# Latent attention in one function: the token choice moved into the first two quads, four banks in the opening, key blocks on ScalarE

## The chip, the cores and the metric

The kernel runs on the 8 cores of one Trainium2 chip. Two cores work on each of the four batch rows; up to the last stages both cores of a pair do the same work on the same data. The metric is the device time of the slowest core, in microseconds (us). TensorE (PE in the profile, PEld for its weight loads), VectorE (DVE), ScalarE (ACT), GpSimd (POOL) and SyncE (SP, which only issues DMAs here) run side by side, each in the order of its own program, and meet at semaphores. PSUM has 8 banks, called 0 to 7 here.

## What is computed

The program is a chain of nine sublayers on `x` of 4 x 512 x 128. The change is in the third, the latent attention (16 heads, 512 tokens per core):

```python
nq  = rms(x @ w_cq);  ckv = rms(x @ w_ckv)          # the latents, 96 and 32 wide
q   = [nq @ w_dq_nope | rope(nq @ w_dq_rope)]       # 96 per head
gate = softmax((x @ w_gate).mean(over tokens))      # 3 numbers
k1  = [ckv @ w_dk_nope | rope(x @ w_krope) / 16]    # the rope part is shared by all heads
v1  = ckv @ w_dv
idx = sort(top_k(x @ w_imp, 32));  sel = x[idx]     # the token choice
ks  = [.. | rope(sel @ w_selk)];  vs = sel @ w_selv
kw  = [.. | rope(x @ w_wink)];    vw = x @ w_winv
out = g0 * attn(q,k1,v1,causal) + g1 * attn(q,ks,vs) + g2 * attn(q,kw,vw,causal)
```

`x` is the layer-normed input, and `out @ w_proj` is added to the residual.

## The kernel before

`mla_prepare` and `mla_heads` are two blocks, one after the other; no engine begins the second before all have ended the first.

`mla_prepare` (from 166.2 to 196.1 us of the span) norms and turns `x` into `YT`, and projects it: importances (bank 2), both latents (bank 1), gates, the shared rope key (banks 0 and 4). ScalarE squares, takes roots and scales the latents and copies them turned to `NCT` (L1304); then four `v1` tiles (L1262, L1310). VectorE ranks the tokens: for each of four tiles of 128 importances it counts the larger ones and the equal ones ahead (`rank`, L1337 to L1345), each instruction waiting for the one before. Who has fewer than 32 ahead is kept (L1374); TensorE counts the kept ones ahead of each (L1268, L1271); VectorE writes four one-hot tiles (L1381). GpSimd ropes the shared key (L1396 to L1404), and VectorE and ScalarE spread it to the four heads of `K1B` (L1388, L1314).

`mla_heads` goes through eight **quads**: four heads each, in turn against the latent keys (even quads) and the window keys (odd quads). For each quad TensorE makes

- a first pass in bfloat16, the **maxima**: eleven items (L1546, masked by L1548), each reduced by VectorE into `NM` (L1824), of which the **turn** item (L1554) makes the operand `AUG` that subtracts the maxima;
- the scores in float32 (L1591) into banks 0 to 3, in three units; ScalarE exponentiates a unit (L1734), GpSimd cuts its diagonal (L1901) and adds up denominators (L1916);
- values and denominators (L1608, L1627, L1619) into banks 4 and 5.

Everything else is an **item** too: a matmul or some into one of the two ring banks 6 and 7, used in turn, and one engine that takes it out. TensorE may fill an item only when the one two places before has been taken. The items stand in the list `OPENING` (before the first quad) and in eight **gaps** between the score parts of each quad (`gaps_of`), which the engines all follow. Quad n carries the maxima of quad n + 1, and the `q`, latent or `win` (window key) products of the next group of heads. `pick` multiplies `Y` by the one-hot tiles (the chosen tokens), `ks` makes their keys (L1522; VectorE ropes them in L1787 to L1796 and lays them out as block-diagonal `KS_blocks` in L1802), `vs` their values; `pick_scores` (L1562), an exponential (L1767), `scale_picked` (L1856 to L1860), `turn_picked` (L1567) and `picked` (L1571) are the attention to the chosen tokens, whose result GpSimd joins (L1933).

For the bfloat16 pass, q and keys are cast into a stage (L1691, L1697, L1725) and moved by SyncE: 4 DMAs of 32 KB for a latent, 12 for q or win (L1480, L1488). The maxima of head j wait for its own 3 of the 12. GpSimd's `rope(k)` (L1894, L1895) goes before each cast. `keep_warm` (L452) is TensorE work that nothing uses.

Of the kernel before, what the change touches and what calls it, by code (L numbers as in the profile page):

```python
# [26 lines left out]
ALU = mybir.AluOpType  # L27
# [1132 lines left out]
def gaps_of(n):  # L1160
# [17 lines left out]
OPENING = [("q", 0, 0), ("q", 0, 1), ("q", 0, 2), ("latent", 0), ("pick",), ("ks", 0), ("window_values", 0),  # L1178
           ("window_values", 1), ("win", 0, 0), ("win", 0, 1), ("win", 0, 2)] + maxima(0)
QUAD_GAPS = [gaps_of(n) for n in range(len(QUADS))]  # L1180
ITEMS = OPENING + [item for gaps in QUAD_GAPS for gap in gaps for item in gap]
ITEM_AT = {item: n for n, item in enumerate(ITEMS)}


def by_vector(item):

    return item[0] in ("max", "ks", "vs", "pick_scores") or item[0] in ("q", "win") and item[2] < 2
# [20 lines left out]
def mla_prepare(nc, m, mw):  # L1208

    rope_in, rope_sin = [m.Q[:, n, :] for n in (0, 1)], [m.Q[:, n, :] for n in (2, 3)]  # L1210
    with ExitStack() as ctx:
        s, used = sems(nc, ctx, "mpre", LN_SEMS + "chain latent squares means roots rroots normed turned laid "
                       "krope gate_sum gates_in gate_mean gmax gexp gates v1 imp before_sum "
                       "kept onehot v1_read ones_laid rope_in rope_parts k_ready k_copied weights")
        with nc.Block() as block:
            @block.sync
            def _(sp):

                sp.dma_start(m.mw[:, 0:2, :], mw[0:2].rearrange("g p c -> p g c")
                             ).then_inc(s["weights"], 16)  # L1220
                sp.wait_ge(s["weights"], 16)
                clear_stale(sp, m)

            @block.tensor
            def _(pe):
                ln_tensor(pe, m, s, 0)

                pe.wait_ge(s["ln_yt"], 1)
                pe.matmul(m.ps[2][:], m.w["m_imp"], m.YT[:], start=True, stop=True).then_inc(s["imp"], 1)
                cq = W_AT["m_cq"][0]  # L1230
                for t in range(NT):
                    pe.matmul(m.ps[1][:, t * P:(t + 1) * P], m.YT[:, t * P:(t + 1) * P],
                              m.w_all[:, cq:cq + P], start=True, stop=True).then_inc(s["latent"], 1)
# [1542 lines left out]
```

## Time and profile before

| | us |
|---|---|
| median of 3 runs (659.04 to 659.38) | 659.19 |
| the profiled execution | 658.0 |
| its span, core 2, the slowest | 656.3 |
| spans of the eight cores | 650.5 to 656.3 |
| latent attention in that span | 166.2 to 410 |

TensorE is busy for 539.2 us (82% of the span), VectorE 373.9, ScalarE 285.2, GpSimd 153.8. A timeline row gives start and duration, in brackets the idle time ahead and what ended it; consecutive alike instructions are merged into one row with a count, and a float32 matmul shows as two passes. [...]

### The profile page before, as it was taken

Reading aid. Unit: us, or ns where it says so; the run is one execution under the profiler, and the core shown is the slowest. Engines: PE = TensorE matmul, PEld = TensorE weight load, DVE = VectorE, ACT = ScalarE, POOL = GpSimd, SP = SyncE. Lnnn points to the kernel's source line nnn. Section 1 sums busy time; section 2 is a strip of 40 time slices with the busy share of each in tenths; the row PEclk is TensorE's granted clock in tenths of the full one; section 3 lists DMA queues with packets and bytes.
Section 4 is the critical chain, followed back from the end, with each engine's and each line's share of the span. In section 5 each row is a group of like instructions: output and inputs, shape, how many; then the busy total and the mean of one; then the engine's idle time right before and its main releaser. Section 6 shows DMA issues by size and latency. Waiting matters only on the chain. (4 is left out here: it accounts for less than half of the span.)

```text
span 656.3 us, 11556 instructions; the slowest of 8 cores (650.5 to 656.3 us)
## 1 busy us (share of the span) xinstructions
PE 539.2 (82%) x4377; PEld 329.6 (50%) x4377; DVE 373.9 (57%) x931; ACT 285.2 (43%) x542; POOL 153.8 (23%) x134
## 2 busy tenths in 40 slices
PE   6887678889767999899899899568988967499973
PEld 3775445456442354354354356344545636367662
DVE  3667686454475537556556462767644257744456
ACT  2312677663434144154244232277766253054521
POOL 3034001200043063674584572400120000000000
PEclk9995899999679699899899899689999977599997
DMA  8400000000201210210010000000000000300000
GB/s 251 148 2 1 0 1 2 1 0 1 81 0 34 65 29 7 63 26 15 20 28 17 15 2 1 1 0 2 2 1 0 1 0 1 117 1 1 1 1 8
DMA packets 7512, 15.59 MB, mean 24 GB/s; under 512 B 1953, under 2 KB 6433, under 8 KB 7202
## 3 DMA queue, kind: packets, MB, share of 16 engines
q1 hardware_dynamic: 7458, 14.86, 7.7%
q8 instruction: 35, 0.57, 0.4%
q14 instruction: 19, 0.16, 0.1%
HBM read 11.05 MB, written 0.13 MB: 17 GB/s over the span
## 5 line engine op out<-in xcount | busy, mean ns | idle before, releaser
L1824 DVE TENSOR_REDUCE NM<-bank 128x1 bf16<-128x512 f32 (+3 forms) x88 | 54.7, 642 | 33.5 <-PE bank L1548 32.8
L911 DVE TENSOR_REDUCE Qp<-bank 128x1 bf16<-128x128 f32 (+3 forms) x128 | 55.1, 483 | 26.8 <-PE bank L488 26.3
L811 ACT ACTIVATE big<-bank 128x512 f32<-128x512 f32 (+1 forms) x96 | 47.5, 529 | 8.4 <-PE bank L497 7.7
L1734 ACT ACTIVATE probs<-bank 128x1024 f32<-128x1024 f32 x32 | 31.0, 1022 | 25.8 <-PE bank L1591 25.8
L486 PE MATMUL bank<-Q,QB 128*128 128x128 bf16 (+3 forms) x128 | 34.7, 318 | 6.3 <-DVE Qp L911 4.6
L495 PE MATMUL bank<-QB,Q 128*128 128x512 bf16 (+3 forms) x128 | 32.3, 305 | 7.1 <-ACT big L811 7.0
L426 POOL COPY A<-g16b 128x512 f32<-128x512 f32 x9 | 5.5, 610 | 137.5 <-DVE g16b L420 137.5
L1901 POOL TENSOR_SCALAR_AFFINE_SELECT probs<-probs 128x512 f32<-128x512 f32 x24 | 14.8, 634 | 71.7 <-ACT probs L1734 71.7
L452 PE MATMUL bank<-X,tables_sb 128*128 128x128 f32 x180 | 26.8, 315 | 4.7 <-PEq L628 1.8
L452 PEld LDWEIGHTS bank<-X,tables_sb 128*128 128x128 f32 x180 | 25.7, 227 | 6.5 <-issue 6.2
L446 ACT ACT_TABLE_LOAD x17 | 21.8, 1283 | 15.7 <-PEq L161 9.7
L488 PE MATMUL bank<-maskqkb,identb 128*128 128x128 bf16 x128 | 27.8, 229 | 0.0
L1699 ACT CAST AUG<-bank 128x512 bf16<-128x512 f32 x8 | 4.7, 585 | 53.2 <-PE bank L1554 53.2
L1591 PE MATMUL bank<-Q 32*128 32x512 f32 (+3 forms) x256 | 27.3, 559 | 0.2 <-ACT probs L1734 0.2
L1048 ACT ACTIVATE big<-bank 128x512 f32<-128x512 f32 x30 | 16.7, 596 | 24.4 <-PE bank L998 24.4
L1546 PE MATMUL bank<-K1B,QB 96*128 96x512 bf16 (+3 forms) x64 | 17.3, 332 | 10.4 <-DVE NM L1824 8.4
L497 PE MATMUL bank<-maskkqb,identb 128*128 128x128 bf16 x128 | 24.9, 222 | 0.0
L495 PEld LDWEIGHTS bank<-QB,Q 128*128 128x128 bf16 x128 | 12.6, 99 | 23.8 <-issue 14.7
L1916 POOL TENSOR_TENSOR den_sum<-probs 128x1536 f32<-128x1536 f32 x7 | 24.0, 3433 | 0.6
L2385 PE MATMUL bank<-probs,PT 128*64 128x128 f32 (+1 forms) x128 | 22.6, 329 | 1.2 <-DVE probs L2487 0.6
L1548 PE MATMUL bank<-maskqkb,identb 128*128 128x128 bf16 (+2 forms) x88 | 22.6, 256 | 0.0
L2388 PE MATMUL bank<-probs,big 128*64 128x128 f32 (+1 forms) x128 | 22.4, 329 | 0.0
(443 smaller groups left out, 1339.5 us busy)
## 6 DMA issues: line engine op xcount, KB each, us to landing
weights_sb<-weights SPq DMA_DIRECT2D x1, 4942.0 KB, 23.0
big<-s_weights SPq DMA_DIRECT2D x1, 1856.0 KB, 8.2
QB<-Kp SPq DMA_DIRECT2D x48, 32.0 KB, 1.9
KWB<-Kp SPq DMA_DIRECT2D x48, 32.0 KB, 1.8
big<-m_weights SPq DMA_DIRECT2D x1, 1280.0 KB, 5.8
big<-m_weights SPq DMA_DIRECT2D x2, 640.0 KB, 4.5
tables_sb<-tables SPq DMA_DIRECT2D x1, 665.0 KB, 8.3
K1B<-Kp SPq DMA_DIRECT2D x16, 32.0 KB, 1.9
```

The costliest lines, as they stand in the source:

```text
L452: pe.matmul(bank[:, 0:P], m.ident, m.X[:, 0, :], start=True, stop=True)
L486: pe.matmul(bank[:, 0:(i + 1) * P], q[:, i * P:(i + 1) * P], k[:, 0:(i + 1) * P], start=True, stop=False, skip_group_check=True)
L488: pe.matmul(bank[:, i * P:(i + 1) * P], m.identb[:], m.mask_qk[:], start=False, stop=True, skip_group_check=True).then_inc(done, 1)
L495: pe.matmul(bank[:, at:at + WIDTH[kt]], k[:, kt * P:(kt + 1) * P], q[:, kt * P:SEQ], start=(n == 0), stop=False, skip_group_check=True)
L497: mm = pe.matmul(bank[:, at:at + P], m.identb[:], m.mask_kq[:], start=False, stop=True, skip_group_check=True)
L811: act.activation(probs[:, n % 6, UNIT_AT[u]:UNIT_AT[u] + unit_cols(u)], m.ps[2 + (3 * n + u) % 2][:, 0:unit_cols(u)], ACT.Exp, scale=scale ...
L911: dve.tensor_reduce(q_parts[:, 8 * (n // 2) + 2 * i + n % 2, MAX_COL:MAX_COL + 1], max_bank(m, 4 * n + i)[:, 0:(i + 1) * P], AX.X, ALU.max ...
L1548: mm = pe.matmul(tiles[:, :, i * P:cols], m.identb[:], m.mask_qk[:].unsqueeze(1).to_broadcast([P, len(heads), P]), start=False, stop=True, ...
L1591: mm = pe.matmul(m.ps[j][:, at:at + WIDTH[kt]], keys, queries, start=(part == 0 and at_piece == 0), stop=(part == 3), skip_group_check=True)
L1734: act.activation(m.probs[u][:, j:j + 2, 0:cols], X[:, j:j + 2, 0:cols], ACT.Exp, scale=scale).then_inc(s["probs"], 1)
L1824: done = dve.tensor_reduce(to, tiles, AX.X, ALU.max, negate=True)
L1916: pool.tensor_tensor(to, before, m.probs[u][:, :, at:at + WIDTH[kt]], ALU.add).then_inc(s["summed"], 1)
```

## The change

`mla_prepare` and `mla_heads` become one function, `latent_attention`, with one list of items.

- The token choice leaves the preparation. VectorE copies the importances and ranks tile 0 between the maxima of the opening, ranks tile 1, 2 and 3 and marks the kept ones in the gaps of quad 0. The count of the kept ones is an item (`before`) in gap 5 of quad 0, and its taking writes the one-hot tiles; `pick` stands at the end of gap 6, `ks` at the end of gap 7. `pick_scores`, `vs`, `turn_picked` and `picked` of the first group go to gaps 2, 3, 6 and 7 of quad 1.
- A rank sums in the instruction itself (three chained instructions for a tile, two for tile 0) and compares each half only once.
- `v1` and all window values become items of the opening, between the first maxima. In the opening items go round four banks (6, 7, 5, 4), later round two as before.
- The latents are squared and scaled half by ScalarE, half by VectorE; the rope products of the shared key and its spreading go to VectorE, and GpSimd keeps one subtraction and one addition.
- `KS_blocks` is written by ScalarE in four instructions (`spread_ks`), and VectorE's two rope sums of `ks` go behind the quad's last gap (`finish_ks`).
- The load of a weight group by SyncE stands ahead of the move of the window keys, one group later.
- Eight `keep_warm` matmuls become six, behind the turned latents.

```diff
     if n == 0:
-        for gap, item in ((3, ("window_values", 2)), (4, ("window_values", 3)), (6, ("vs",))):
+        for gap, item in ((5, ("before",)), (6, ("pick",)), (7, ("ks", 0))):
+            plan[gap].append(item)
+        plan[5].remove(("pick_scores", 0))
+    if n == 1:
+        plan[3].remove(("turn_picked", 0))
+        plan[5].remove(("picked", 0))
+        for gap, item in ((2, ("pick_scores", 0)), (3, ("vs",)), (6, ("turn_picked", 0)), (7, ("picked", 0))):
             plan[gap].append(item)
...
-OPENING = [("q", 0, 0), ("q", 0, 1), ("q", 0, 2), ("latent", 0), ("pick",), ("ks", 0), ("window_values", 0),
-           ("window_values", 1), ("win", 0, 0), ("win", 0, 1), ("win", 0, 2)] + maxima(0)
+OPENING = [("q", 0, 0), ("q", 0, 1), ("q", 0, 2), ("latent", 0), ("win", 0, 0), ("win", 0, 1), ("win", 0, 2),
+           ("v1", 0), ("v1", 1)]
+for at, item in enumerate(maxima(0)):
+    OPENING += [item] + {0: [("v1", 2)], 1: [("v1", 3)], 2: [("window_values", 0)], 3: [("window_values", 1)],
+                         5: [("window_values", 2)], 7: [("window_values", 3)]}.get(at, [])
...
+BANK = [(6, 7, 5, 4)[n % 4] if n < len(OPENING) else 6 + n % 2 for n in range(len(ITEMS))]
+BEFORE = [max([k for k in range(n) if BANK[k] == BANK[n]], default=None) for n in range(len(ITEMS))]
...
+                def spread_ks(g):
+                    act.wait_ge(s["ks_parts"], 4 * g + 4)
+                    if g:
+                        wait_filled(act, ("pick_scores", g - 1))
+                    for j in range(4):
+                        act.activation(m.KS_blocks[:, :, KEEP * j:KEEP * j + KEEP], m.KS[:].rearrange("p (n k) -> p n k", k=KEEP),
+                                       ACT.Copy, scale=m.t["block"][:, KEEP * j:KEEP * j + 1]).then_inc(s["ks_ready"], 1)
...
+                def rank(t):
+                    r, mine = slice(t * P, (t + 1) * P), m.own[:, t:t + 1]
+                    link(dve.tensor_scalar(m.R[:, t * P:SEQ], m.imp[:, t * P:SEQ], mine, 0.0, ALU.is_gt, ALU.add,
+                                           accum_out=m.own[:, 4 + t:5 + t]))
+                    if t:
+                        link(dve.tensor_scalar(m.R[:, 0:t * P], m.imp[:, 0:t * P], mine, 0.0, ALU.is_ge, ALU.add,
+                                               accum_out=m.own[:, 8 + t:9 + t]))
+                    link(dve.scalar_tensor_tensor(m.R[:, r], m.imp[:, r], mine, m.t["below"], ALU.is_equal, ALU.mult,
+                                                  accum_out=m.own[:, 12 + t:13 + t]))
...
+                    if n == 0:
+                        finish_ks(0)
+                    if x == WINDOW and g + 1 < NG:
+                        finish_ks(g + 1)
```

TensorE in the opening, from the turned latents on. Before, `v1` (L1262), the counts (L1268, L1271) and the idle work (L452) stand ahead of the q products (L1514), then come `pick` (L1526), `ks` (L1522), window values (L1532) and win (L1516):

```order
385 L1253 MATMUL bank<-tables_sb,B 128x128 x4
386 L1262 MATMUL bank<-weights_sb,big 128x512 x4
387 L1268 MATMUL bank<-small,tables_sb 128x4
...
391 L452 MATMUL bank<-X,tables_sb 128x128 x8
...
394 L1514 MATMUL bank<-big 128x512 x3
395 L1518 MATMUL bank<-big 128x512
396 L1526 MATMUL bank<-Aall,Y 128x128 x4
397 L1522 MATMUL bank<-probs,big 128x32 x3
398 L1532 MATMUL bank<-weights_sb,YT 128x512 x2
399 L1516 MATMUL bank<-YT,big 128x512 x3
400 L1546 MATMUL bank<-K1B,QB 128x512
```

The same place now (L452 idle work, L1333 q, L1337 latent, L1494 gate means, L1335 win, L1344 `v1`, L1375 the first maxima):

```order
384 L1486 MATMUL bank<-tables_sb,B 128x128 x4
385 L452 MATMUL bank<-X,tables_sb 128x128 x6
386 L1333 MATMUL bank<-big 128x512 x3
387 L1337 MATMUL bank<-big 128x512
388 L1494 MATMUL bank<-small,ones 128x3 x4
389 L1335 MATMUL bank<-YT,big 128x512 x3
390 L1344 MATMUL bank<-weights_sb,big 128x512 x2
391 L1375 MATMUL bank<-K1B,QB 128x512
392 L1377 MATMUL bank<-maskqkb,identb 128x128
393 L1344 MATMUL bank<-weights_sb,big 128x512
```

The q products stand directly behind the turned latents and six idle matmuls; the choice is gone from here, and the window values follow between later maxima.

VectorE in quad 0, from the taking of q part 1, before (L1824 is a maximum, L1810 and L1814 take `pick_scores`, L1817 `vs`):

```order
209 L1781 TENSOR_TENSOR Q<-bank,tables_sb 128x512
210 L1782 TENSOR_TENSOR big<-bank,tables_sb 128x512
211 L1824 TENSOR_REDUCE NM<-bank 128x1 x4
212 L1810 TENSOR_REDUCE g<-bank 128x16
213 L1814 TENSOR_TENSOR big<-bank,g 128x512
214 L1824 TENSOR_REDUCE NM<-bank 128x1 x3
```

And now (L1849 to L1854 rank tile 2 and then 3, L1858 to L1860 keep, L1719 and L1722 take `before` and write the one-hot tiles, L1735 is a maximum):

```order
208 L1854 SCALAR_TENSOR_TENSOR R,own<-big,own,tables_sb 128x128
209 L1735 TENSOR_REDUCE NM<-bank 128x1
210 L1849 TENSOR_SCALAR R,own<-big,own 128x128
211 L1852 TENSOR_SCALAR R,own<-big,own 128x384
212 L1854 SCALAR_TENSOR_TENSOR R,own<-big,own,tables_sb 128x128
213 L1858 TENSOR_TENSOR own<-own 128x4
214 L1859 TENSOR_TENSOR own<-own 128x3
215 L1860 TENSOR_SCALAR small<-own 128x4
216 L1735 TENSOR_REDUCE NM<-bank 128x1 x3
217 L1719 COPY own<-bank 128x4
218 L1722 TENSOR_SCALAR Aall<-tables_sb,own,small 128x128 x4
219 L1735 TENSOR_REDUCE NM<-bank 128x1 x2
```

Between the maxima of gaps 3 and 4 stand now the rank of tile 3 and three short instructions, and the one-hot tiles stand ahead of the maxima of gap 6.

VectorE at the end of quad 1, from the maxima of gap 4 on; before:

```order
232 L1824 TENSOR_REDUCE NM<-bank 128x1 x4
233 L1787 TENSOR_TENSOR KS<-bank,tables_sb 128x64
234 L1789 TENSOR_TENSOR KS_sin<-bank,tables_sb 128x64
235 L1791 COPY KS<-bank 128x32
236 L1794 TENSOR_TENSOR KS<-KS,KS_sin 128x32
237 L1796 TENSOR_TENSOR KS<-KS,KS_sin 128x32
238 L1802 TENSOR_TENSOR probs<-KS,tables_sb 128x384
239 L1824 TENSOR_REDUCE NM<-bank 128x1
```

and now (L1775 to L1779 is `scale_picked`):

```order
240 L1735 TENSOR_REDUCE NM<-bank 128x1 x4
241 L1775 TENSOR_REDUCE g<-big 128x16
242 L1777 RECIPROCAL g64b<-g 128x16
243 L1779 TENSOR_TENSOR big<-big,g64b 128x512
244 L1703 TENSOR_TENSOR KS<-bank,tables_sb 128x64
245 L1705 TENSOR_TENSOR KS_sin<-bank,tables_sb 128x64
246 L1707 COPY KS<-bank 128x32
247 L1735 TENSOR_REDUCE NM<-bank 128x1
```

The three instructions behind the copy of `ks` are gone from between the maxima, in quads 1, 3 and 5 alike; in quad 1 alone `scale_picked` has come in ahead of them.

## Rows read from the trace of the kernel before

**Rows 1.** Stages: us, busy (count) of PE, PEld, DVE, ACT, POOL, PEclk, DMA, GB/s.

```profile
166.20:196.10 29.90, 20.93 (x70) 14.10 (x71) 18.34 (x59) 13.42 (x39) 7.78 (x7) 0.72 0.13 44
196.10:219.40 23.30, 17.65 (x59) 6.71 (x59) 12.49 (x24) 6.95 (x11) 4.97 (x4) 0.87 0.15 36
219.40:248.10 28.70, 26.57 (x208) 12.70 (x207) 11.34 (x18) 10.34 (x15) 11.99 (x9) 0.93 0.17 46
248.10:271.20 23.10, 20.99 (x210) 10.12 (x209) 15.70 (x28) 9.11 (x13) 12.81 (x10) 1.00 0.11 27
```

**Rows 2.** The same view in steps of 2 us, where the granted clock falls.

```profile
214.00:216.00 2.00, 1.64 (x8) 0.51 (x6) 1.42 (x3) 0.00 (x0) 0.00 (x0) 0.50 0.20 49
...
222.00:224.00 2.00, 2.00 (x13) 0.70 (x6) 0.00 (x0) 0.22 (x1) 0.00 (x0) 0.59 0.74 253
...
272.00:274.00 2.00, 2.00 (x16) 0.74 (x8) 0.01 (x1) 0.00 (x0) 1.67 (x1) 0.50 0.14 54
```

**Rows 3.** Timeline of the preparation and opening, by engine: start, duration, engine, line.

```profile
175.53 3.76 PE L1240 MATMUL bank<-YT,weights_sb 128*128 128x512 f32 x4
...
180.82 0.74 ACT L1304 ACTIVATE big<-bank,weights_sb 128x512 f32<-128x512 f32 x1
...
193.46 1.21 DVE L1388 CAST K1B<-Q 32x2048 bf16<-32x2048 f32 x1
...
196.11 2.06 PE L1514 MATMUL bank<-big 128*128 128x512 f32 x4 [0.30 <-PEq L1215]
197.35 0.69 DVE L1781 TENSOR_TENSOR Q<-bank,tables_sb 128x512 f32<-128x512 f32 x1 [2.68 <-PE bank L1514]
...
202.50 1.05 ACT L1725 CAST Kp<-Q 128x1024 bf16<-128x1024 f32 x1
```

**Rows 4.** Timeline of SyncE's queue, the same stretch.

```profile
202.15 2.51 SPq L1488 DMA_DIRECT2D K1B<-Kp  x4
204.77 7.50 SPq L1480 DMA_DIRECT2D QB<-Kp  x12
```

**Rows 5.** Timeline of TensorE from head 3's first maximum on, quads 0 and 1.

```profile
213.62 0.58 PE L1546 MATMUL bank<-K1B,QB 96*128 96x512 bf16 x1 [1.43 <-DVE NM L1824]
...
219.40 3.80 PE L1591 MATMUL bank<-Q 32*128 32x512 f32 x16
...
238.64 2.95 PE L1562 MATMUL bank<-probs,Q 128*128 128x128 f32 x24
...
247.54 0.40 PE L1546 MATMUL bank<-KWB,QB 96*128 96x128 bf16 x4 [0.46 <-DVE NM L1824]
...
248.09 2.00 PE L1591 MATMUL bank<-Q,K 32*128 32x512 f32 x16
...
267.08 0.39 PE L1546 MATMUL bank<-K1B,QB 96*128 96x256 bf16 x2 [0.32 <-DVE KS L1791]
...
270.06 0.39 PE L1546 MATMUL bank<-K1B,QB 96*128 96x256 bf16 x2 [1.69 <-DVE NM L1824]
...
271.20 3.65 PE L1591 MATMUL bank<-Q 32*128 32x512 f32 x16
```

**Rows 6.** Timeline of GpSimd at the end of quad 1.

```profile
264.34 3.43 POOL L1916 TENSOR_TENSOR den_sum<-probs 128x1536 f32<-128x1536 f32 x1
```

**Rows 7.** Instruction groups by line, durations min/median/max in ns.

```profile
L1802 DVE TENSOR_TENSOR probs<-KS,tables_sb x4: 557/1570/1574, 204.3 to 363.4; 128x384 f32<-128x384 f32 x4
...
L1343 DVE SCALAR_TENSOR_TENSOR R<-big,own,tables_sb x4: 351/796/1255, 177.6 to 188.8; 128x128 f32<-128x128 f32 x4
```

**Rows 8.** Timeline of VectorE and GpSimd in the ranking, and the one-hot tiles.

```profile
184.24 1.27 POOL L1401 TENSOR_TENSOR Q<-Q 128x512 f32<-128x512 f32 x1
...
184.88 0.78 DVE L1340 TENSOR_SCALAR R<-big,own 128x256 f32<-128x256 f32 x1
...
188.34 0.42 DVE L1340 TENSOR_SCALAR R<-big,own 128x384 f32<-128x384 f32 x1
...
192.43 1.11 DVE L1381 TENSOR_SCALAR Aall<-tables_sb,own,small 128x128 f32<-128x128 f32 x4
```

More of the change, by code:

```diff
@@ L1412, in mla_heads @@
     with ExitStack() as ctx:
-        s, used = sems(nc, ctx, "mla", "weights_even weights_odd filled vector_took scalar_took plain nope roped cast "
+        s, used = sems(nc, ctx, "mla", LN_SEMS + "weights chain latent copied squares means roots rroots scalar_normed vector_normed "
+                       "turned laid krope rope_parts k_ready k_copied gate_sum gates_in gate_mean gmax gexp gates imp kept onehot "
+                       "ones_laid weights_even weights_odd filled vector_took scalar_took plain nope roped cast "
                        "moved_q0 moved_q1 moved_q2 moved_q3 moved_win0 moved_win1 moved_win2 moved_win3 "
@@ L1523, in put @@
                                            m.SELT[:, 0:KEEP], start=True, stop=True)
+                    elif kind == "v1":
+                        mm = pe.matmul(bank, m.NCT[:, item[1] * P:(item[1] + 1) * P], m.w["m_dv"], start=True, stop=True)
+                    elif kind == "before":
+                        pe.wait_ge(s["kept"], 1)
+                        pe.matmul(bank[:, 0:4], m.t["before"], m.small[:, 20:24], start=True, stop=False, skip_group_check=True)
+                        for t in range(1, NT):
+                            mm = pe.matmul(bank[:, t:4], m.ones[:], m.small[:, 20:24 - t], start=False, stop=True,
+                                           skip_group_check=True)
                     elif kind == "pick":
+                        pe.wait_ge(s["onehot"], NT)
                         for t in range(NT):
@@ L1599, in values @@
                     pe.wait_ge(s["cut"], cuts_count(n, u))
+                    if not n and u == 0:
+                        for bank in (4, 5):
+                            wait_taken(pe, OPENING[max(k for k in range(len(OPENING)) if BANK[k] == bank)])
                     if n and u == 0:
@@ L1701, in take @@
                         done = act.copy(m.SELT, bank[:, 0:P])
+                    elif kind == "v1":
+                        done = act.activation(m.V1[:, item[1], :, :].rearrange("p h d -> p (h d)"), bank, ACT.Copy,
+                                              scale=m.gates[:, 0:1])
                     elif kind == "window_values":
@@ L1755, in _ @@
                         take_num(n - 1)
+                    if x == LATENT and g:
+                        spread_ks(g)
                     take_all(gaps[2] + gaps[3])
@@ L1863, in _ @@
+                largest_gate()
+                spread_key(1)
+                scale_gates()
+                take(("win", 0, 0))
+                take(("win", 0, 1))
+                for at, item in enumerate(maxima(0)):
+                    take(item)
+                    if at == 0:
+                        copy_importance()
+                    if at == 1:
+                        own_importance()
+                    if at == 2:
+                        rank(0)
                 for n, (g, x) in enumerate(QUADS):
```

396 lines of the change are left out of this document (197 added, 199 removed).

## The prediction

> **What bounds the kernel now.** I read the busy time by stages first. From quad 0 on TensorE is the engine that counts: busy 26.57 of 28.7 us in quad 0, 20.99 of 23.1 in quad 1 [rows 1]. In the preparation and the opening nobody is: TensorE is busy 20.93 of 29.9 us and 17.65 of 23.3, VectorE 18.34 and 12.49 [rows 1]. So two things can be won: the 53.2 us from 166.2 to the first scores (219.40), which are a chain of waits, and the holes in the quads.
>
> The timeline of the first stretch shows the chain. The turned latents are copied by 181.56, but the q products, which need only them and their weights, start at 196.11 [rows 3]: between stand ranking, one-hot tiles, the cast of the shared key (193.46 to 194.67) and the block's end. From there it runs q, cast, the moves of SyncE (4 issues in 2.51 us, 12 in 7.50) [rows 4], and the maxima that wait for them, head 3 at 213.62, 8.85 us after the first q issue; scores 5.78 us later [rows 4, 5]. The granted clock is 0.50 from 214 on and back at 1.00 only after 223, and the first scores take 3.80 us where quad 1's take 2.00 [rows 2, 5].
>
> In the quads TensorE stands twice near the end of quad 1, 0.32 us until `ks` is copied and 1.69 us until VectorE has taken a maximum, and then runs at clock 0.50: the next first scores take 3.65 us [rows 2, 5]. The same pair of holes (0.32 or 0.33, and 1.69) and the same slow scores (3.61, 3.56) stand in quads 3 and 5, three times in all. VectorE is late there because `KS_blocks` takes 1.57 us and not the 0.56 of its fastest run [rows 6, 7].
>
> **Part 1, the opening.** TensorE's work ahead of the turned latents is the same, in another order, and ends in both at 179.1 (the q-key products at clock 0.5, 175.53 + 3.76 less the overlap) [rows 3]; the clock returns there: four passes of the kind take 3.76 before and 2.06 after [rows 3]. New: the four transposes follow at once (about 0.65), `NCT` 0.74 [rows 3], ready at 180.7, 0.9 earlier. Six idle matmuls at full clock take 12 passes of 0.12, so q starts at 181.2, not 196.1. Three q, one latent, 1.03 each (half of 2.06 in [rows 3]), to 185.3; VectorE takes q parts 0 and 1 from 182.3 to 184.75 (0.6 per instruction back to back). GpSimd's rope is 2.5 us (two of 1.27, as in [rows 8]), the cast 1.05 [rows 3]. But VectorE now spreads the shared key in that moment (two casts of 1.21) [rows 3], and such an instruction and GpSimd's keep each other waiting (below): 0.4 to 1.5 us. The cast then ends at 189.5 to 190.6, and SyncE, free at 189.1 after the latent's four, issues q at 190.2, against 204.77 [rows 4]. That is 14.5 earlier. Head 3's maximum: 190.2 + 8.85 = 199.1. Behind it stand seven maxima (0.3 to 0.55 each at full clock, 2.8 together) and three window values (1.05 each), 5.9 us with head 3's own, so the first scores start at about 205.0: **14.4 us gained**. The ring of four is worth nothing itself, since moves pace the maxima; it lets `v1` and window values lie between them. By that TensorE is busy 1.4 of each 1.85 us of waiting instead of 0.6, and I take the clock as full: first scores 2.00 instead of 3.80, **1.8 gained**. The copy of the importances, the own values and rank 0 (0.7, 1.3, 1.2) lie between maxima 1.85 apart, covered. Bounds: 11 to 15.5 for the chain, 0 to 1.8 for the clock.
>
> **Part 2, quad 0** (measured from its turn item). Out of TensorE's row go `pick_scores` (2.95 with overlap, 2.8) [rows 5], and two window values with a hole of 0.56 behind them, 2.7; `vs`, 1.1, moves to quad 1. In come the counts, 1.0, `pick` 1.15 and `ks` 0.75. With nothing late that is about 3.0 us less. Late can be the choice. VectorE takes q part 1 by +5.3; rank 1, 2, 3 cost 1.5, 1.5 to 2.5 (its two-input instruction takes 0.35 alone and 1.25 beside a GpSimd instruction [rows 7]; GpSimd ropes then), 1.5, and keeping 0.6, with two maxima between: kept at +12.5, the count filled at +14.7, which is 0.5 late. The one-hot tiles come at +15.0. GpSimd has begun its denominator sum of 3.43 us [rows 6] at +14.3. A one-input VectorE instruction of 384 columns takes 0.42 with GpSimd idle, one of 256 takes 0.78 beside a GpSimd sum, and ends (185.66) just behind that sum (185.51) [rows 8]. So I let the tiles wait to +17.8, some even for the 1.27 us sum behind it: last at +19.5, not +16.1 (4 in 1.11 [rows 8]). `pick`, due at +17.6, waits for them and for the maxima behind them on VectorE, to +20.1. The quad ends at +24.3, before at +24.96: 0.7 gained; and a hole of 3 us will cost the clock, 1.7 as in [rows 5]. **1.0 lost**. Bounds: 3 gained (tiles not held up) to 4 lost (half clock for longer).
>
> [...]
>
> **Part 3, quad 1.** `pick_scores` 2.8 and `vs` 1.05 come in. VectorE now does `scale_picked` at the end, behind the maxima of gap 5; its product has two SBUF inputs and GpSimd is in its 3.43 us sum [rows 6]. By the order of items the product is due 2.5 us before that sum ends, and takes 1.0: `ks`, behind it on VectorE, is taken at 3.1 us after TensorE wants the bank, and then `turn_picked` and `picked` stand in the row. From the start of the quad to its end I count 28.5 us, against 23.1 [rows 1]: **5.4 lost**, the slow clock behind it as before. Bounds: 2 lost (3.85 more work, the old holes of 2.0 gone) to 7.
>
> **Part 4, quads 3 and 5.** VectorE's three instructions behind the copy of `ks` (0.69, 0.18, 1.57: 2.4 us) leave. The maxima are then taken as they fill; the hole of 1.69 and 0.3 of waiting close, 2.0 us, and with only 0.3 of idle left the clock should stay, as at the end of quad 0 (and of 2 and 4), where a hole of 0.46 leaves the next scores at 2.00 [rows 5]. That is 1.6 to 1.65 more. **3.6 gained in each, 7.2**. `finish_ks` then waits for GpSimd at the quad's end, where VectorE is idle for 4 us. ScalarE's four instructions (about 0.9) stand behind the copy of the numerators, with 0.4 of slack at the latent item in quads 2, 4 and 6: free, at worst 0.5 each. SyncE's weight load is issued later than before but quads ahead of its use: free; were the cover gone, it would hold the q products of quad 2.
>
> **Sum.** 14.4 + 1.8 - 1.0 - 5.4 + 7.2 = 17.0. Span 656.3 to 639.3, the execution 658.0 to 641.0; the median of before lies 1.2 above its profiled execution, so **642.2**.
>
> **Rivals.**
> *VectorE and GpSimd miss each other* (0.22). If the one-hot tiles are not held up, quad 0 gives 3.0: 638.2. If `scale_picked` is not either, quad 1 loses 1.9 and its clock comes back: 16.2 + 3.0 - 0.3 + 7.2 = 26.1, 633.1. For it: my times at both places are exact to about 1 us, and 1 us decides who is first. Against: both sums are long.
> *The holes in quads 3 and 5 close but the clock falls all the same* (0.13): 3.3 less, 645.5.
> *The opening is slower than a bare chain* (0.13): clock 0.50 until the scores, and casts and rope in the worse order: 11 and 0 in place of 14.4 and 1.8, 647.4.
> *Slower than before* (0.04): the hole in gap 6 of quad 0 drops the clock and it stays down, since quad 1 ends with another hole of 3 us. Work at 0.50 takes twice as long; it decides from 17 us of full-clock work so done, and all of quad 1's 23 and quad 2's first half gives 659.2 - 17 + 35 = 677. Against it: the longest such stretch while TensorE was busy is 9.8 us (213.4 to 223.2).
> *The change does not do what it says* (0.03): a wait of the opening that I do not see, such as bank 4 on the shared key's products, puts the q chain back; within the range.
>
> **How the numbers follow.** Forecast 0.45, its own range 639 to 645. The range reaches from the first rival's far end to beyond the third's: 633 to 650, leaving out 0.13. A measurement of this kernel tells 0.2% (1.3 us) from no change. Faster by more: everything but the slower case and a sliver, 0.95; same 0.01; slower 0.04.
>
> **What would show it.** In the profile after: first q product near 181, first q issue near 190, first scores near 205 in 2.0 us; quad 0 from its first scores 26 us long with a hole of 3 us ahead of `pick`, and a one-hot instruction longer than 1 us; quad 1 28.5 us with a stretched product of `scale_picked` and a hole of 3 us ahead of the second maximum behind `ks`; quads 3 and 5 about 21.1 us long with no hole over 0.5, and 2.0 us scores behind them. The forecast is wrong if q starts after 184, if granted clock is 0.50 between 190 and 205, or if either hole is absent.

## The result and the profile after

| | before | changed |
|---|---|---|
| median, us | 659.12 (4 runs beside it) | 647.76 |
| ratio, 95% interval | 1 | 0.9825 (0.9806 to 0.9845) |
| profiled execution, us | 658.0 | 647.7 |
| its span; spans of the cores | 656.3; 650.5 to 656.3 | 646.0; 637.9 to 646.0 |

The change takes 11.4 us; forecast were 17.0. A second measurement gave 647.11 against 658.02, 0.9827 (0.9810 to 0.9843). An execution in which the cores of a die are granted a lower clock is longer (one of the changed kernel took 700.7 us, with cores 4 to 7 at a mean of 0.79 to 0.80 and the others at 0.92), and the ratios leave these out; in one group of runs (key blocks back, key spread behind the rope, the first of all three edits) most were of this kind, so there I read single cores that kept the higher clock.

The next table gives the time of each stretch on all eight cores. A stretch begins at the stage's first layer-norm row on VectorE (L112) or at a quad's turn item on TensorE (L1554 before, L1383 now) and ends at the next such row; "quad 0" is from its turn item to quad 1's. In brackets the core that was the slowest of its execution (2 before, 7 now). The second run of the changed kernel has one more case, two cores with 33.5 in quad 0 (below).

| stretch | before | changed | forecast of the change |
|---|---|---|---|
| ahead of the stage | 164.8 to 168.4 (166.2) | 165.4 to 170.8 (170.8) | 0 |
| opening | 53.3 to 54.4 (56.9) | 37.4 to 37.9 (37.4) | -16.2 |
| quad 0 | 26.7 (26.9) | 30.5 to 31.0 (31.0) | +1.0 |
| quad 1 | 24.4 to 24.7 (24.8) | 29.2 to 30.1 (30.1) | +5.4 |
| quads 2, 4, 6 | 23.0, 23.0, 19.5 | the same | 0 |
| quad 3 | 24.6 to 24.7 | 21.1 | -3.6 |
| quad 5 | 24.7 to 24.8 | 21.1 | -3.6 |
| from quad 7's turn item to the end | 266.1 (266.6) | 267.2 to 269.1 (269.1) | 0 |

Where the time went shows in the chain of the opening first. The timeline of core 7 of the changed kernel, from the turned latents on (start, duration, engine, line; its stage starts at 170.78):

```profile
181.02 0.66 PE L1486 MATMUL bank<-tables_sb,B 128*128 128x128 f32 x4
181.51 1.50 PE L452 MATMUL bank<-X,tables_sb 128*128 128x128 f32 x12
182.85 2.74 PE L1333 MATMUL bank<-big 128*128 128x512 f32 x6
...
206.26 1.14 PE L1423 MATMUL bank<-Q 32*128 32x512 f32 x8
```

The same of VectorE, GpSimd, ScalarE and SyncE's queue:

```profile
186.32 1.21 DVE L1822 CAST K1B<-Q 32x2048 bf16<-32x2048 f32 x1
...
187.81 1.92 DVE L1822 CAST K1B<-Q 32x2048 bf16<-32x2048 f32 x1
...
186.55 2.11 POOL L1933 TENSOR_TENSOR Q<-Q,big 128x512 f32<-128x512 f32 x1 [2.60 <-DVE big L1696]
188.62 2.24 POOL L1934 TENSOR_TENSOR Q<-Q,big 128x512 f32<-128x512 f32 x1
...
190.89 1.05 ACT L1599 CAST Kp<-Q 128x1024 bf16<-128x1024 f32 x1 [2.78 <-POOL Q L1934]
...
192.02 7.31 SPq L1293 DMA_DIRECT2D QB<-Kp  x12
```

The q products follow the turned latents and the idle work at once, 12.1 us into the stage and not 29.9 [rows 3]. GpSimd's two rope instructions take 4.35 us beside VectorE's two casts. The q moves are issued 21.2 us into the stage (38.5 before, [rows 4]), the first scores begin at 35.5 (53.2 before, [rows 5]).

TensorE's clock is not full all the way. Core 7, columns as in [rows 1], where PEclk is the granted clock as a share of the full one:

```profile
196.00:198.00 2.00, 2.00 (x5) 0.46 (x4) 1.14 (x2) 1.38 (x2) 0.08 (x1) 0.50 0.19 49
```

It falls so to 0.50 on five of the eight cores (1, 3, 5, 6 and 7), on core 7 after TensorE has been busy for 2.8 of 6 us (190 to 196), and is back at 1.00 before the first scores (206.26). From the first q product to the first scores core 7 takes 23.4 us and core 0, whose clock stays at 1.00 there, 23.1: it costs little.

Then quad 0 loses what was not forecast. GpSimd and VectorE there:

```profile
222.41 3.42 POOL L1955 TENSOR_TENSOR den_sum<-probs 128x1536 f32<-128x1536 f32 x1
225.91 1.26 POOL L1955 TENSOR_TENSOR den_sum<-den_sum,probs 128x512 f32<-128x512 f32 x1
227.12 0.63 POOL L1940 TENSOR_SCALAR_AFFINE_SELECT big<-big 128x512 f32<-128x512 f32 x1
227.84 2.34 POOL L1955 TENSOR_TENSOR den_sum<-den_sum,big 128x1024 f32<-128x1024 f32 x1
...
222.80 7.46 DVE L1722 TENSOR_SCALAR Aall<-tables_sb,own,small 128x128 f32<-128x128 f32 x4
```

Four one-hot tiles that took 1.11 together [rows 8] take 7.46 us. Narrower views show the first and the last of them:

```profile
222.80 3.12 DVE L1722 TENSOR_SCALAR Aall<-tables_sb,own,small 128x128 f32<-128x128 f32 x1
...
227.75 2.50 DVE L1722 TENSOR_SCALAR Aall<-tables_sb,own,small 128x128 f32<-128x128 f32 x1
```

The first ends at 225.92, just behind GpSimd's first sum (225.83), the last just behind its last (230.18), and the two between at 227.25 and 227.84, behind its other two ends (227.17 and 227.75): one tile for one GpSimd instruction. On all eight cores the longest of the four takes 3.12 to 3.14 us. TensorE meanwhile, and at the end of quad 1:

```profile
230.78 2.07 PE L1354 MATMUL bank<-Aall,Y 128*128 128x128 f32 x8 [6.05 <-DVE NM L1735]
...
261.06 0.61 PE L1375 MATMUL bank<-K1B,QB 96*128 96x256 bf16 x2 [2.76 <-DVE KS L1707]
...
267.34 2.00 PE L1423 MATMUL bank<-Q 32*128 32x512 f32 x16
```

It stands 6.05 us ahead of `pick`, and 2.76 behind `ks`. The second hole's source is one product of `scale_picked` in VectorE's timeline, beside a sum of GpSimd:

```profile
256.67 3.42 POOL L1955 TENSOR_TENSOR den_sum<-probs 128x1536 f32<-128x1536 f32 x1
...
257.43 3.21 DVE L1779 TENSOR_TENSOR big<-big,g64b 128x512 f32<-128x512 f32 x1
```

The stretches of core 7 show both holes and the clock behind them, 0.59 and 0.53. `pick` takes 2.07 us there, and 1.16 at full clock in a run below:

```profile
206.20:224.70 18.50, 17.58 (x165) 8.35 (x164) 14.91 (x36) 8.02 (x11) 6.71 (x6) 1.00 0.07 19
224.70:230.80 6.10, 0.05 (x2) 0.02 (x1) 6.10 (x6) 0.61 (x2) 5.31 (x4) 0.88 0.19 48
230.80:237.30 6.50, 6.35 (x37) 3.90 (x37) 2.40 (x4) 0.27 (x1) 0.00 (x0) 0.59 0.00 0
237.30:260.00 22.70, 21.00 (x211) 11.51 (x210) 14.87 (x27) 9.83 (x16) 8.94 (x7) 1.00 0.16 48
260.00:267.30 7.30, 6.24 (x25) 2.70 (x25) 3.76 (x10) 0.59 (x1) 1.69 (x2) 0.53 0.00 0
```

Cores differ by how long the clock stays down: over the last 7 us of quad 1 core 0, whose quad takes 29.2, has 0.76 where core 7 with its 30.1 has 0.53.

Quads 2 to 5 answer to the slow scores of [rows 2]; 23.0 and 21.1 us, all at full clock:

```profile
267.30:290.30 23.00, 22.54 (x224) 11.71 (x223) 11.89 (x20) 11.16 (x19) 16.87 (x14) 1.00 0.08 20
290.30:311.40 21.10, 20.77 (x210) 10.20 (x210) 13.17 (x26) 9.12 (x13) 12.59 (x10) 1.00 0.19 53
```

### The profile page after: what moved, and what is told of

It reads as the page before. It is cut to its first block and busy times, and to the rows that moved or that the text cites. A ratio compares the mean times of both kernels' runs of the same rounds, so it can differ in the third digit from the quotient of the medians.

```text
span 646.0 us, 11577 instructions; the slowest of 8 cores (637.9 to 646.0 us)
## 1 busy us (share of the span) xinstructions
PE 530.9 (82%) x4373; PEld 328.6 (51%) x4373; DVE 379.6 (59%) x949; ACT 285.6 (44%) x543; POOL 149.5 (23%) x130
## 5 line engine op out<-in xcount | busy, mean ns | idle before, releaser
L1735 DVE TENSOR_REDUCE NM<-bank 128x1 bf16<-128x512 f32 (+3 forms) x88 | 54.5, 641 | 31.9 <-PE bank L1377 31.1
L1620 ACT ACTIVATE probs<-bank 128x1024 f32<-128x1024 f32 x32 | 31.0, 1022 | 28.2 <-PE bank L1423 28.2
L1940 POOL TENSOR_SCALAR_AFFINE_SELECT probs<-probs 128x512 f32<-128x512 f32 x24 | 14.9, 638 | 65.8 <-ACT probs L1620 65.7
L452 PE MATMUL bank<-X,tables_sb 128*128 128x128 f32 x176 | 24.5, 301 | 4.7 <-PEq L628 1.8
L452 PEld LDWEIGHTS bank<-X,tables_sb 128*128 128x128 f32 x176 | 23.6, 215 | 6.6 <-issue 6.3
L486 PEld LDWEIGHTS bank<-Q,QB 128*128 128x128 bf16 x128 | 12.7, 99 | 19.2 <-DVE Qp L911 13.2
L1423 PE MATMUL bank<-Q,Qp 32*128 32x512 f32 (+3 forms) x256 | 21.6, 451 | 0.6 <-ACT probs L1620 0.6
L1423 PE MATMUL bank<-Q,K 32*128 32x512 f32 (+3 forms) x256 | 21.6, 451 | 0.0
```

The source lines that it names most:

```text
L452: pe.matmul(bank[:, 0:P], m.ident, m.X[:, 0, :], start=True, stop=True)
L486: pe.matmul(bank[:, 0:(i + 1) * P], q[:, i * P:(i + 1) * P], k[:, 0:(i + 1) * P], start=True, stop=False, skip_group_check=True)
L1423: mm = pe.matmul(m.ps[j][:, at:at + WIDTH[kt]], keys, queries, start=(part == 0 and at_piece == 0), stop=(part == 3), skip_group_check=True)
L1620: act.activation(m.probs[u][:, j:j + 2, 0:cols], X[:, j:j + 2, 0:cols], ACT.Exp, scale=scale).then_inc(s["probs"], 1)
L1735: done = dve.tensor_reduce(to, tiles, AX.X, ALU.max, negate=True)
```

## Experiments

My theory after the result: quad 0 and quad 1 lose to one cause, VectorE's instruction and GpSimd's sum shutting each other out. Its rivals: the tiles wait for something else, or the time saved there is lost at the next wait.

**One-hot tiles in the accumulating form.**

```diff
-                                              ALU.is_equal, ALU.mult).then_inc(s["onehot"], 1)
+                                              ALU.is_equal, ALU.mult, accum_out=m.own[:, t:t + 1]).then_inc(s["onehot"], 1)
```

> The four one-hot instructions of VectorE write a sum into a spare column as well, which nothing reads; the tiles stay as they are. In the changed kernel these four take 7.46 us (222.80 to 230.18) beside GpSimd's sums and TensorE stands 6.05 us ahead of `pick`. Theory (the plain form and a GpSimd instruction exclude each other, the accumulating form does not, as rank's instructions beside GpSimd suggest): the four take 1.2 to 1.6 us, the hole shrinks to under 1 us, the clock does not fall, and the time from quad 0's turn item to quad 1's goes from 30.7 to 22.5 to 25 us, the kernel 6 to 8 us faster than the changed one. Rival (any VectorE instruction on the shared memory waits for GpSimd, or the tiles wait for something else): 30.7 stays, no change. A third (the hole closes but the time is given back at the next wait): quad 0 shorter, the kernel less than 3 us faster.

638.43 us, ratio 0.9699 (0.9651 to 0.9748). Against what I wrote, the tiles do not stay as they are. My reading, which no trace shows, is that the second operation makes the sum here, as it makes the count in rank's own instructions, and does not multiply the tile by the kept mark; by it the kernel leaves that part of the choice out. The number and size of the instructions stay. The line's own view on core 7:

```profile
L1722 DVE TENSOR_SCALAR_CACHE_REDUCE Aall<-tables_sb,own,small x4: 401/403/406, 217.5 to 218.4; 128x128 f32<-128x128 f32 x4
```

and GpSimd lay in the same sum at that time:

```profile
217.08 3.44 POOL L1955 TENSOR_TENSOR den_sum<-probs 128x1536 f32<-128x1536 f32 x1
```

Each takes 0.40 us, and behind each stands a reading of the accumulator of 0.08. Quad 0 is 23.4 us on every core read, 7.2 less on a typical one; quad 1 stays at 29.1 to 29.4. So in this place it is the plain form of the instruction that waits (7.46 us for the four), not any access of VectorE (1.4 us for the four with an accumulator, 217.46 to 218.86).

**GpSimd's sum behind the tiles.**

```diff
                 def add(n, u):
                     pool.wait_ge(s["cut"], cuts_count(n, u))
+                    if (n, u) == (0, 1):
+                        pool.wait_ge(s["onehot"], NT)
```

> GpSimd does not begin its 3.43 us sum of quad 0 before the four one-hot tiles are written; nothing else is changed. Theory (it is the overlap in time with GpSimd that stretches them): the sum starts about 1.5 us later, near 224, the four take 1.1 to 1.3 us, the hole ahead of `pick` is about 1 us, and quad 0 is 5 to 8 us shorter, as with the accumulating form. Rival (GpSimd's sums are themselves on the path, since the denominators and quad 1 wait for them): the hole closes but quad 1 grows by the 1.5 us. If the tiles stay at 7 us with GpSimd idle, the cause is not GpSimd.

635.90 us, 0.9673 (0.9647 to 0.9699). On core 7:

```profile
L1722 DVE TENSOR_SCALAR Aall<-tables_sb,own,small x4: 339/340/345, 219.5 to 220.2; 128x128 f32<-128x128 f32 x4
...
220.73 3.44 POOL L1957 TENSOR_TENSOR den_sum<-probs 128x1536 f32<-128x1536 f32 x1 [1.73 <-DVE Aall L1722]
...
221.83 1.16 PE L1354 MATMUL bank<-Aall,Y 128*128 128x128 f32 x8 [0.43 <-DVE NM L1735]
...
226.38 2.00 PE L1423 MATMUL bank<-Q,K 32*128 32x512 f32 x16
```

The plain form is as fast as ever when GpSimd idles. The hole is 0.43 us, `pick` runs at full clock, quad 0 is 23.4 again, and nobody misses the sum that starts 1.7 later: quad 1 has not grown. One edit keeps the overlap in time and changes the form, the other keeps the form and takes the overlap away, and both give the same 23.4; that is my proof of the cause.

**GpSimd's sum in quad 1 behind `scale_picked`.** The same wait, `if (n, u) == (1, 1): pool.wait_ge(s["picked_scaled"], 1)`.

> GpSimd does not begin its 3.43 us sum of quad 1 before VectorE's product of `scale_picked` is done; the sum then starts some 1.8 us later. Theory (the product, 3.21 us there and 1.00 elsewhere, is held by the sum, and by that the hole of 2.76 us behind `ks`): the product takes 1.0, the hole shrinks to about 0.6, quad 1 (turn item to turn item) goes from 29.5 to 26 to 27.5, the kernel 2 to 3.7 us faster than the changed one. Rival (the delayed sum holds GpSimd's later steps, the join and the second sum, for which quad 2 waits): quad 1 shorter but quad 2 longer, change under 1 us.

640.88 us, 0.9746 (0.9723 to 0.9770). Core 7, quad 1's end:

```profile
251.32 0.69 DVE L1779 TENSOR_TENSOR big<-big,g64b 128x512 f32<-128x512 f32 x1
...
252.51 0.39 PE L1375 MATMUL bank<-K1B,QB 96*128 96x256 bf16 x2 [0.32 <-DVE KS L1707]
```

3.21 us become 0.69 and 2.76 become 0.32. Quad 1 is 25.6 on every core read, quad 2 stays at 23.0: 3.6 to 4.6 gained, a little more than the 2.0 to 3.5 that I expected from 29.5. The rival, a longer quad 2, fell.

**Accumulating tiles and the later sum of quad 1 together.**

> The accumulating one-hot tiles and the later sum of quad 1 together. If the two causes are separate and TensorE's clock stays up through both, the gains add: 8 to 11 us faster than the changed kernel, about 637 to 640 us. If quad 1's sum comes at another moment against `scale_picked` once quad 0 is shorter, less than the sum of the two.

632.69 us, 0.9614 (0.9587 to 0.9641), again, by my reading, with the kept mark left out of the tiles. 23.4 and 25.6 both: in the quads they add.

The whole times fell by more than I had written for the three kernels whose time I had forecast: against 647.8 by 9.4 us for the accumulating tiles (6 to 8 written), 6.9 for the later sum of quad 1 (2 to 3.7) and 15.1 here (8 to 11), of which quads 0 and 1 have 10.8 to 12.1. The rest lies outside the stage: the tail from quad 7's turn item takes 266.6 to 268.1 here and 267.2 to 269.1 in the first profile of the changed kernel, and the stretch ahead of the stage differs from one execution to the next.

**Both sums later**, beside the changed kernel once more:

> The changed kernel itself, unaltered, in the company of the others. First measured 647.8 us against 659.1 before (0.9825); the trace of the later sum of quad 0 shows 7.2 us less than it in the latent attention, but its time is 11.9 us lower. If the rest is the chip and the hour, this run is at a ratio of 0.977 to 0.983 and the stages outside the latent attention take other lengths than in the first profile, by core; quads 0 and 1 again 30.5 to 31.0 and 29.1 to 30.1 from turn item to turn item.

647.11 us, 0.9827 (0.9810 to 0.9843). The forecast of this run held only in part: quads 0 and 1 lay at 30.5 to 31.1 and 29.2 to 30.3, but on two cores quad 0 took 33.5. Their hole ahead of `pick` is the same (6.07 us on core 0), but the granted clock is 0.50 through the 11 us behind it, and the next first scores take 3.80 us.

> GpSimd waits with its 3.43 us sum in quad 0 for the one-hot tiles and in quad 1 for the product of `scale_picked`. Alone these took quad 0 from 30.6 to 23.45 and quad 1 from 29.4 to 25.56. If the two are separate: 23.45 and 25.6 in one kernel, 11.0 us less than the changed kernel in the latent attention, a ratio to before of 0.96 to 0.965, the time 630 to 634. If quad 1 shifts against GpSimd because quad 0 is shorter: 26 to 27.5 there and 1 to 2 us less gain.

632.01 us, 0.9596 (0.9582 to 0.9610), spans 625.8 to 630.5. Quad 0 23.4 and quad 1 25.6 on all eight cores. It stands 15.1 us below the changed kernel of the same group, of which the way from the stage's start to quad 7's turn item has 10.8 to 14.9, by core; what is over lies outside it. The clock no longer falls in these quads. Core 3, from a quad's first scores to the next's:

```profile
204.60:227.20 22.60, 20.79 (x193) 10.49 (x185) 16.25 (x42) 8.90 (x13) 9.89 (x9) 1.00 0.10 26
227.20:252.00 24.80, 24.13 (x235) 13.21 (x235) 16.96 (x33) 10.30 (x17) 11.47 (x9) 1.00 0.15 45
```

**A ring of two banks in the opening.**

```diff
-BANK = [(6, 7, 5, 4)[n % 4] if n < len(OPENING) else 6 + n % 2 for n in range(len(ITEMS))]
+BANK = [6 + n % 2 for n in range(len(ITEMS))]
...
-                        for bank in (4, 5):
-                            wait_taken(pe, OPENING[max(k for k in range(len(OPENING)) if BANK[k] == bank)])
+                        pe.wait_ge(s["rope_parts"], 4)
```

> In the opening the items take turns on two banks (6 and 7) in place of four; the order of items stays. My reading was that the ring of four is worth nothing itself, since SyncE's moves pace the maxima. If so, the stretch from the stage's start to the first turn item stays at 37.4 to 37.9 us, within 0.5. Rival (each item waits for the drain of the one two before it, and the q and window products queue up before the moves): 1 to 4 us longer, since VectorE's key spreads and gate steps then hold the banks of the window products. Against both: with fewer items ahead TensorE idles more and its clock may fall, which would show as 3.8 in place of 2.0 us for the first scores.

650.63 us, 0.9887 (0.9874 to 0.9900). The opening takes 40.9 to 42.8 us, by core 3.4 to 5.1 more than in the changed kernel beside it: my reading falls, and the rival's 1 to 4 us hold on three cores and are passed on five. Core 3, which has its q moves issued 21.2 us into the stage as the changed kernel does:

```profile
193.11 2.08 PE L1335 MATMUL bank<-YT,big 128*128 128x512 f32 x2 [2.66 <-DVE big L1695]
...
200.25 1.13 PE L1344 MATMUL bank<-weights_sb,big 128*128 128x512 f32 x2 [0.50 <-ACT B L1573]
...
202.16 1.13 PE L1360 MATMUL bank<-weights_sb,YT 128*128 128x512 f32 x2 [0.50 <-ACT B L1573]
```

The window product stands 2.66 us until VectorE, behind its casts, has taken the one two places before; the first maximum then comes 27.2 us into the stage (24.4 on core 7 of the changed kernel), and behind it each value product waits some 0.50 for ScalarE's reading of the one two places before. The moves, issued at the same moment as in the changed kernel, would have let the maxima come sooner. The four banks hold about a quarter of what the opening gains.

**Key blocks alone, in the kernel before.** `spread_ks` as in the change's diff, with ScalarE writing the key blocks of every even quad, and `finish_ks` behind the last gap of quads 1, 3 and 5; the rest is the kernel before.

> The kernel before with one part of the change alone: ScalarE writes the key blocks of quads 2, 4 and 6 and VectorE's two rope sums stand behind the last gap. My step said 3.6 us in each of quads 3 and 5 (2.0 of holes, 1.6 of clock), measured 24.7 to 21.1. Here quad 1 has the same pair of holes, so three times 3.6: 10.8 us less than before, ratio 0.982 to 0.986; quads 1, 3, 5 at 21.1, the others as before. Rival (the gain needs the choice of tokens out of the opening): below 5 us.

646.79 us, 0.9835 (0.9811 to 0.9858). Quads 1, 3 and 5 take 21.1 each on all cores, 3.3 to 3.7 less. The end of quad 1, core 3:

```profile
264.85 0.39 PE L1546 MATMUL bank<-K1B,QB 96*128 96x256 bf16 x2 [0.33 <-DVE KS L1803]
...
266.94 2.00 PE L1591 MATMUL bank<-Q 32*128 32x512 f32 x16
```

The 0.33 stays, the 1.69 is gone, the scores take 2.00 and not 3.65 [rows 5]. This part alone brings as much as the whole change, 11.2 us against 10.9 in this group. The rest of the change wins some 16 us in the opening, gives back 4 in quad 0 and 8 to 9 in quad 1 (29.2 to 30.1 for 21.1, of which 3.85 are work that was moved there), and the few that are left went outside the stage.

**Key blocks back on VectorE, in the changed kernel.** VectorE's three instructions between the maxima as before, for quads 2, 4 and 6.

> The changed kernel with VectorE writing the key blocks of quads 2, 4 and 6 between the maxima, as before. If the step on quads 3 and 5 was right, these go from 21.1 back to 24.6 to 24.8 each and quad 1 grows too, since the rope sums and the product come behind its `ks`, ahead of `picked` and its last maxima: by 2 to 3.5. In all 9 to 10.5 us slower than the changed kernel, ratio to before 0.996 to 0.999: the rest of the change would then bring nearly nothing in sum. If the trade between VectorE and ScalarE does not matter there, 0.982 stays.

The time of the kernel can't be set against the forecast here: its one usable execution took 662.3 us beside 665.8 and more for the kernel before. On cores 2 to 5 quad 1 takes 30.9 to 32.2, quad 3 23.1 to 25.4, quad 5 24.4 to 24.6. Core 4, quad 3's end:

```profile
309.07 0.39 PE L1375 MATMUL bank<-K1B,QB 96*128 96x256 bf16 x2 [1.70 <-DVE NM L1742]
...
310.21 3.46 PE L1423 MATMUL bank<-Q 32*128 32x512 f32 x16
```

The hole of 1.70 and the slow scores are back together; only core 5's quad 3, with 23.1, has the hole (1.68) with scores at full clock behind it, so the hole's 2.0 us are certain and the clock's 1.5 are not. In quad 1 it costs some 1 to 2.5, a little less than I said.

**The key spread behind the rope.**

```diff
                 take(("q", 0, 1))
-                spread_key(0)
                 largest_gate()
-                spread_key(1)
                 scale_gates()
+                dve.wait_ge(s["roped"], 2)
+                spread_key(0)
+                spread_key(1)
```

> In the opening VectorE does its gate steps first, waits for GpSimd's two rope instructions of q, and only then spreads the shared key (two casts). In the changed kernel rope and casts lie together and take 2.11 and 2.24 us (rope) and 1.21 and 1.92 (casts), where 1.27, 1.26 and 1.21 are the free ones. Theory (they hold each other, and rope is on the chain to the q moves): rope ends 1.8 us earlier, the first q move is issued 1.8 us earlier, and the stretch from the stage's start to the first turn item goes from 37.3 to 37.9 down to 35.9 to 36.6, a little less than 1.8, since the last window product is taken 0.5 later and the second value product waits for it. Rival (the value products, not the moves, pace the maxima): under 0.5 us gained, or something lost. The rest as in the changed kernel: ratio 0.979 to 0.983.

Its times (ratio 0.9705, 0.9641 to 0.9769, beside runs of before at 665.8 and more) say nothing to the needed 0.2%. The trace does. Core 5, whose stage starts at 165.56:

```profile
181.63 1.27 POOL L1934 TENSOR_TENSOR Q<-Q,big 128x512 f32<-128x512 f32 x1 [2.59 <-DVE big L1696]
182.86 1.26 POOL L1935 TENSOR_TENSOR Q<-Q,big 128x512 f32<-128x512 f32 x1
...
184.16 2.46 DVE L1822 CAST K1B<-Q 32x2048 bf16<-32x2048 f32 x2
...
185.36 7.31 SPq L1293 DMA_DIRECT2D QB<-Kp  x12
```

4.35 us of rope become 2.49; the q moves are issued 19.8 us into the stage, 1.4 earlier and not the 1.8 that I wrote; SyncE's four moves of the latent, from 182.79 on, end there together with the cast. The opening takes 35.6 to 36.3 on seven cores and 37.2 on one.

**All three edits**, twice:

> Both later sums of GpSimd and the later spread of the key together. If the gains add: first turn item at 35.9 to 36.6 from the stage's start, quad 0 23.45, quad 1 25.56, the others unchanged; 12 us less than the changed kernel in the latent attention, the ratio to before 0.957 to 0.960 against 0.9596 with the sums alone, about 630.5. If the opening's gain is eaten by the clock's moment in a later stage, within 1 us of the version with the sums alone.

> The version with all three edits, unaltered, once more, since the runs of before beside it lay at 669 us and its own spread from 630 to 642. On cores whose clock was not disturbed the trace gave first turn items at 35.6 to 37.4 us, quad 0 23.44 and quad 1 25.55. If the 1.3 us of the opening reach the end: 1 to 1.5 us below the version with the two later sums, ratio to before 0.957 to 0.959. If it is lost in the clock's moment in the feed-forward stage or behind the latent attention: 0.959 to 0.961.

The first run's time (ratio 0.9497, 0.9441 to 0.9554, beside the same runs of before at 665.8 and more) tells nothing at the scale of 1 us; its cores show 23.4 and 25.6 in quads 0 and 1. The second: 632.32 us, 0.9600 (0.9560 to 0.9639), spans 623.0 to 628.2, openings 35.9 to 36.3 and one of 37.5. The opening's 1.3 to 1.6 us are there in the trace, but the time can't be told from the version with the later sums. Behind the stage, three of its cores take 268.6 to 269.6 us and five 265.7 to 266.1 for the same work; the slowest, core 4, is one of the three.

## Why the prediction was right, and where not

The forecast was 642.2 in a range of 633 to 650; measured 647.8. The direction was right and so were the places of the gains and losses; the sum was 5.6 us too good. The slowest core's span came out 6.7 longer than forecast (646.0 for 639.3), and the table gives its parts: quad 0 +3.1, the opening -3.3, what lies ahead of the stage +4.6, what lies behind it +2.6, all else -0.3. The first two have different causes and cancel by luck; what is left is nearly all from outside the stage. So that 647.8 lies near the forecast says little of its terms, and they are gone through one by one.

**Part 1, the opening: the shortened chain was right, its size came by luck of the core.** Forecast 16.2; seven cores gained 15.5 to 17.0, core 2 19.2. I worked on core 2 alone, whose shared-key products ran at clock 0.50, 3.76 us [rows 3], where core 0 of the same execution shows

```profile
175.33 1.96 PE L1240 MATMUL bank<-YT,weights_sb 128*128 128x512 f32 x4
```

Cores 1, 4 and 6 had slow ones too, 3.4 to 3.5 us. Core 2 alone had all of its idle work ahead of q at 0.50 as well, 3.76 us where the others took 2.0 to 3.0, and first scores of 3.80 us where the others took 2.6 to 3.3. The seven others were 2.5 to 3.6 us quicker over the opening, and the 1.8 that I set for the scores was there to be won on core 2 alone. In the changed kernel these products take 2.6 to 3.5 us, so they are still slow in part, but what stands ahead of q is done sooner: the q products start at 12.1 to 12.8 us into the stage and not the 15.0 that I carried over. Rope beside the casts cost 1.86, above my 0.4 to 1.5. First scores in 2.0 us at full clock: as forecast. But a granted clock of 0.50 between 190 and 205 was a sign that I had named for the forecast being wrong, and it was there on five cores, from 24 to 28 us into the stage; it was short and cost some 0.3 us. "The ring of four is worth nothing itself" was wrong, by 3.4 to 5.1 us; since the change has the ring, the sum did not suffer.

**Part 2, quad 0: the step that failed.** Forecast 1.0 lost, measured 3.7 to 4.4 by core, on five cores beyond my bound of 4, and 6.8 on the two cores of the second run whose clock stayed down. The place and the cause were right, and so was the price of the clock (1.7 forecast; 1.9 by core 7 against the version with later sums: its quad is 7.56 longer, 5.62 of it hole), though I looked for it in the next first scores, which took 2.00. The mis-sized term is how long the tiles are held up: I let them wait out the sum of 3.43 us and "some even for the 1.27 us sum behind it", last tile at +19.5, a hole of 3 us and a quad of 26 from its first scores on (31.0 on core 7). In truth every one of the four waited for a GpSimd instruction of its own, through the cut and the third sum too, and the hole was 6.05. Without any hold-up I had the quad at 3.0 less than before; with the sum later it measured 3.2 less.

**Part 3, quad 1: right in sum, with the clock's price at another place.** Forecast 5.4 lost, measured 4.5 to 5.7; product stretched to 3.21 us, hole 2.76 (3.1 forecast), half clock behind it. But I had 28.5 us from first scores to first scores, and then slow scores of 3.65 as before. On core 7 it was 30.1 (237.26 to 267.34), and the scores took 2.00: the clock's price, 2.1 us by the version with the later sum (30.1 less 25.6 and less 2.4 of hole), lay inside the quad and not behind it.

**Part 4, quads 3 and 5: right.** 3.5 to 3.7 each on every core, 21.1 us long, shown from both sides by the kernel before with this part alone (three times 3.3 to 3.7) and by its undoing.

**Outside the stage: no term of mine, 7 us on the slowest core.** The code there is the same. Ahead of the stage the second run of the changed kernel has 164.8 to 168.0, as before has; the 170.8 is that execution's. Behind it, the difference goes with the granted clock. Gated attention in three stretches, on core 0 before and on core 7 of the changed kernel:

```profile
522.80:532.00 9.20, 6.33 (x13) 2.99 (x14) 5.22 (x23) 4.11 (x7) 0.00 (x0) 0.81 0.00 0
532.00:541.00 9.00, 5.27 (x28) 3.61 (x28) 6.30 (x21) 5.84 (x9) 0.00 (x0) 0.76 0.01 2
541.00:551.00 10.00, 7.65 (x57) 6.68 (x56) 6.70 (x20) 2.53 (x10) 0.00 (x0) 0.84 0.00 1
```

```profile
513.70:523.00 9.30, 6.41 (x10) 2.85 (x11) 4.74 (x21) 3.88 (x7) 0.00 (x0) 0.63 0.01 2
523.00:533.00 10.00, 6.37 (x32) 4.32 (x31) 7.06 (x22) 6.25 (x10) 0.00 (x0) 0.84 0.01 2
533.00:545.00 12.00, 9.69 (x55) 8.54 (x54) 6.51 (x19) 2.31 (x9) 0.00 (x0) 0.64 0.00 0
```

The first and the last stretch have the lower clock in the changed kernel, the middle one the higher; in all it is 31.3 us at a mean of 0.70 against 28.2 at 0.80, which is the whole difference of the tails (269.1 and 266.1). From quad 7's turn item to the end undisturbed cores of all versions take 265.7 to 269.6. In the changed kernel's first profile the cores with 31.0 in quad 0 have 269.1 there and those with 30.5 to 30.6 have 267.2 to 267.4, and in its second the two with 33.5 have 266.5. So in these sixteen spans the tail differs with what quad 0 had taken; why was not settled.

**Rivals.** That VectorE and GpSimd miss each other gave 638.2, or 633.1 with quad 1 too; made by hand, it measured 635.9 and 632.0. Quads 3 and 5 kept their clock, and the clock did not stay down into quad 2, so the second rival and the slower one fell (it took work at 0.50 as twice as long; the first scores take 3.80 us there for 2.00 at 1.00, 1.9 times). The third, a slower opening, fell too, and so did the last, a q chain held back: the q products start 12.1 us into the stage.

Beside the same sum of GpSimd, a one-hot tile took up to 3.12 us in the plain form and 0.40 in the accumulating one.

## What to carry over

Where VectorE has a run of short plain copies or scalings with another engine waiting, look at what GpSimd does for the whole length that the run would take if each instruction waited once (here 7.46 us for 1.11); GpSimd's work with slack should be told to wait for it, which here cost one semaphore wait and brought 7 us of quad 0. Before adding up terms on the slowest core, compare its stretches with the other cores': what it alone had is neither the change's to gain nor sure to come again. Set each term beside its own measurement, since a sum can come near by errors that cancel. And measure the parts of a large change alone: here one small part was worth the whole.

## What was not expected of the hardware

- Four VectorE instructions of 0.34 us each, queued one behind the other beside four GpSimd instructions in a row, took 7.46 us: each of them ended 0.07 to 0.09 us behind the end of one GpSimd instruction, the first behind the first and so on to the fourth, not all four behind the first.
- GpSimd suffers as well: two rope instructions of 1.27 took 2.11 and 2.24 us beside VectorE's casts of 32 partitions.
- Adding an accumulator to `tensor_scalar` cost 0.06 us (0.40 for 0.34), and 0.08 more for the reading behind it, and beside the same sum of GpSimd none of the four was stretched (0.40 to 0.41 each). That it costs the second operation is my reading and not shown by a trace.
- A stretch of unchanged code outside the changed stage moved by up to 3 us with the granted clock (a mean of 0.80 against 0.70 in gated attention), more than some of the terms that I had worked out to a tenth.
